# Output scatters twelve groups behind the gathers, one batch of x[dst] moved to the first stage, a third keep buffer

### What does this kernel compute?

```python
h = jnp.maximum(_layernorm(x), 0.0)
x = x + L0(h)      # twice: segment_sum((h @ W)[src], dst) + b, relu in between
h = jnp.maximum(_layernorm(x), 0.0)
x = x + L1(h)      # per edge: concat(h[dst], h[src], e) @ W_pre; mean, min, max, std per dst; three scalings; W_post; W_lin
```

### Which lines change?

The diff below is nearly whole. The order of GpSimd's indirect DMAs changes: the first stage gathers 20 batches of x[dst] instead of 19, no batch is gathered inside the third stage, and group g is scattered after `own(g+12)` instead of `own(g+9)`. The output rows now use all three `xdrow` buffers (12 groups instead of 8), and the semaphores of `xd_gathered` and `xs_gathered` also serve the scatters and the gathers of the third stage. The mask of the second stage has three buffers instead of two.

```diff
--- before.py
+++ after.py
@@ -30,13 +30,16 @@
 W = D + 1
 
 NXA, NXL = 12, 6
-EARLY = EB - 6
-BETWEEN = (EB - 6, EB - 5, EB - 1)
-AFTER = (EB - 4, EB - 3)
-STARTING = EB - 2
-TURN = (*range(EARLY), *BETWEEN, *AFTER, STARTING)
-XS_N, XD_N, XB_N, Y_N, X2_N, R2_N, O_N = 3, 4, 3, 12, 7, 6, 8
-SCATTER = 9
+EARLY = EB - 5
+BETWEEN = (EB - 5, EB - 4, EB - 1)
+AFTER = (EB - 3, EB - 2)
+TURN = (*range(EARLY), *BETWEEN, *AFTER)
+XS_N, XD_N, XB_N, X2_N, R2_N = 3, 4, 3, 7, 6
+KP_N = 3
+Y_N = XS_N * BATCH
+O_N = 3 * BATCH
+SCATTER = 12
+RUN = 1
 assert N == (NB - 1) * ROWS + NTAIL * BT and E == (G - 1) * GROUP + ETAIL * TILES
 STEPS = 2 * G
 BASE, END = 16512, 229368
@@ -47,6 +50,16 @@
 
     at = TURN.index(n)
     return sum(groups_in(TURN[t]) * TILES for t in range(at % 3, at, 3))
+
+
+def all_ends(k):
+
+    return sum(groups_in(n) * TILES for n in TURN[k::3])
+
+
+def all_sources(n):
+
+    return TILES * sum(groups_in(bq % EB) > n % BATCH for bq in range(n // BATCH, 2 * EB, XS_N))
 
 
 def groups_in(batch):
@@ -181,7 +194,7 @@
         a1 = Room(nc, shared, END)
         XS = [a1(f"XS{n}", [P, BT, W]) for n in range(XS_N)]
         XD = [a1(f"XD{n}", [P, BT, D]) for n in range(XD_N)]
-        kp = [a1(f"kp{n}", [D, ROWS], BF16) for n in range(2)]
+        kp = [a1(f"kp{n}", [D, ROWS], BF16) for n in range(KP_N)]
         parts = [a1(f"parts{n}", [P, 2 * TILES, 6]) for n in range(2)]
         mv = [a1(f"mv{n}", [P, 2 * TILES, 2]) for n in range(2)]
         h8 = [a1(f"h8{n}", [P, 2 * TILES, D]) for n in range(2)]
@@ -206,7 +219,7 @@
         m2 = [a2(f"m2_{n}", [P, TILES, D]) for n in range(2)]
         var = [a2(f"var_{n}", [P, TILES, D]) for n in range(2)]
         t0, t1, t2 = (a2(f"t{n}_3", [P, TILES, D]) for n in range(3))
-        o_rows = [xdrow[1 + n // 4][:, TILES * (n % 4):TILES * (n % 4) + TILES, :] for n in range(O_N)]
+        o_rows = [xdrow[n // BATCH][:, TILES * (n % BATCH):TILES * (n % BATCH) + TILES, :] for n in range(O_N)]
 
 
         a3 = Room(nc, max(a0.at, a1.at, a2.at), END)
@@ -259,17 +272,19 @@
         s_tab, s_tabpe, s_slot = sem("row_sums"), sem("row_sums_ranked"), sem("slot_columns")
         s_copied = sem("node_rows_copied")
         xa_loaded, xl_loaded, xa_stored = sem("xa_loaded"), sems("xl_loaded", NXL), sems("xa_stored", NXA)
-        xd_gathered, xd_stored = sems("xd_gathered", 3), sems("xd_stored", 3)
+        xd_gathered, xd_stored = sems("xd_gathered_results_scattered", 3), sems("xd_stored", 3)
+        results_scattered = xd_gathered
         s_dv, s_pe, s_ac = sem("setup_vector"), sem("setup_products"), sem("setup_scalar")
         s_def, s_wrow, s_wready = sem("defaults_stored"), sem("weight_rows_moved"), sem("setup_links")
         s_masks, s_maskst = sem("masks_ready"), sem("masks_stored")
         s_deg, s_degT = sem("degree_rows"), sem("degree_rows_turned")
         s_done0 = sem("first_stage_done")
 
-        xs_gathered = [sems(f"xs_gathered{n}", BATCH) for n in range(XS_N)]
+        xs_gathered = [sems(f"xs_gathered_own{n}", BATCH) for n in range(XS_N)]
+        hop2_gathered = [t for n in range(XS_N) for t in xs_gathered[n]]
         xs_stored, xd_loaded, out_stored1 = sems("xs_stored", XS_N), sems("node_rows_loaded", XD_N), sems(
             "node_rows_stored", XD_N)
-        kp_loaded, hop_stored = sems("keep_loaded", 2), sems("hop_stored", 2)
+        kp_loaded, hop_stored = sems("keep_loaded", KP_N), sems("hop_stored", 2)
         biased, halves_ready, moments_ready, std_ready, inverted, recips, h_ready = (sem(t) for t in (
             "biased", "halves_ready", "moments_ready", "std_ready", "inverted", "recips", "h_ready"))
         transposed, dT_ready, scanned, hop_product, dense_product, hop_ready, dense_ready = (
@@ -278,7 +293,6 @@
 
         xb_loaded, ec_loaded, mk_loaded = sems("batch_loaded", XB_N), sems("edge_attr_loaded", 2), sems(
             "masks_loaded", 2)
-        hop2_gathered, out_stored3 = sems("hop2_gathered", Y_N), sems("out_stored", O_N)
         summed, halves_ready3, moments_ready3, std_ready3, inverted3, recips3, h_ready3 = (sem(t + "_3") for t in (
             "summed", "halves_ready", "moments_ready", "std_ready", "inverted", "recips", "h_ready"))
         catT_done, hdT_done, catT_ready, hdT_ready, msg_done, ext_done, sums_in, sums_scanned, extremes_scanned = (
@@ -401,11 +415,11 @@
 
             def load_keep(bq):
                 m = groups_in(bq % EB) * GROUP
-                if bq >= 2:
-                    hold(scanned, last_step(bq - 2) + 1)
+                if bq >= KP_N:
+                    hold(scanned, last_step(bq - KP_N) + 1)
                 at = (bq % EB) * ROWS
-                sp.dma_start(kp[bq % 2][:, 0:m], masks_d[0:1, at:at + m].to_broadcast([D, m])).then_inc(
-                    kp_loaded[bq % 2], 16)
+                sp.dma_start(kp[bq % KP_N][:, 0:m], masks_d[0:1, at:at + m].to_broadcast([D, m])).then_inc(
+                    kp_loaded[bq % KP_N], 16)
 
             def save_sources(b):
                 n = groups_in(b)
@@ -461,8 +475,8 @@
                 v = masks_d.rearrange("(o m) e -> o m e", o=1)[:, :, b * ROWS:b * ROWS + m]
                 sp.dma_start(masks[k][:, :, 0:m], v.to_broadcast([P, 2, m])).then_inc(mk_loaded[k], 16)
 
-            load_keep(0)
-            load_keep(1)
+            for bq in range(KP_N):
+                load_keep(bq)
             for nb in range(XD_N):
                 load_nodes(nb)
 
@@ -470,8 +484,8 @@
                 for bq in range(2 * EB):
                     if I == last_step(bq) + 4:
                         save_hop(bq)
-                        if bq + 2 < 2 * EB:
-                            load_keep(bq + 2)
+                        if bq + KP_N < 2 * EB:
+                            load_keep(bq + KP_N)
                     if bq < EB and I == last_step(bq):
                         save_sources(bq)
                 nb, q = divmod(I - 7, BATCH)
@@ -505,8 +519,6 @@
             for b in range(XB_N):
                 load_own3(b)
             for b in range(2, EB):
-                if b == 3:
-                    save_ends(STARTING)
                 if b + 1 == EARLY:
                     for n in range(3):
                         sp.wait_ge(xd_stored[n], 16 * len(range(n, EB, 3)))
@@ -516,8 +528,8 @@
                     load_own3(b + 1)
                 load_edges3(b)
                 load_masks3(b)
-            for n in range(O_N):
-                sp.wait_ge(out_stored3[n], 64 * len(range(n, G, O_N)))
+            for k in range(3):
+                sp.wait_ge(results_scattered[k], 16 * all_ends(k) + 64 * sum(groups_in(b) for b in range(k, EB, 3)))
 
 
         @block.gpsimd
@@ -605,17 +617,18 @@
                 pool.wait_ge(out_ready, g + 1)
                 settle(pool)
                 for k in range(TILES):
-                    scatter(out, sidx_i[:, k, g:g + 1], o_rows[g % O_N][:, k, :], out_stored3[g % O_N])
-
-            for g in range(G + SCATTER):
-                if g < G:
-                    own(g)
-                if g == SCATTER:
-                    ends(STARTING)
+                    scatter(out, sidx_i[:, k, g:g + 1], o_rows[g % O_N][:, k, :], results_scattered[g // BATCH % 3])
+
+            for g0 in range(0, G + SCATTER, RUN):
+                for g in range(g0, g0 + RUN):
+                    if g < G:
+                        own(g)
+                if g0 == SCATTER:
                     for n in range(XD_N):
                         pool.wait_ge(out_stored1[n], 16 * len(range(n, NB, XD_N)))
-                if g >= SCATTER:
-                    results(g - SCATTER)
+                for g in range(g0 - SCATTER, g0 - SCATTER + RUN):
+                    if 0 <= g < G:
+                        results(g)
 
 
         @block.tensor
@@ -1188,11 +1201,11 @@
             def scan(J):
                 bq, q = edge_batch(J)
                 dve.wait_ge(transposed, J + 1)
-                dve.wait_ge(kp_loaded[bq % 2], 16 * (bq // 2 + 1))
+                dve.wait_ge(kp_loaded[bq % KP_N], 16 * (bq // KP_N + 1))
                 need(dve, scanned, J)
                 need(dve, hop_product, J - 1)
                 state = S[1 - J % 2][0:D, GROUP - 1:GROUP] if J % G else 0.0
-                V.tensor_tensor_scan(S[J % 2][0:D, :], kp[bq % 2][:, q * GROUP:(q + 1) * GROUP], pT[J % 2][0:D, :], state,
+                V.tensor_tensor_scan(S[J % 2][0:D, :], kp[bq % KP_N][:, q * GROUP:(q + 1) * GROUP], pT[J % 2][0:D, :], state,
                                      ALU.mult, ALU.add).then_inc(scanned, 1)
 
             def node_results(J):
@@ -1231,7 +1244,7 @@
                 part = slice(q * TILES, (q + 1) * TILES)
                 dve.wait_ge(xb_loaded[b % XB_N], 48 * (b // XB_N + 1))
                 V.tensor_tensor(x2[i % X2_N][:, TILES:, :], XDb[b % XB_N][:, part, :], HB[b % XB_N][:, part, :], ALU.add)
-                dve.wait_ge(hop2_gathered[i % Y_N], 64 * (i // Y_N + 1))
```

(10 more changed lines are left out.)

### What does the profiler show before the change?

One profiled execution on the slowest core, in us unless ns is written; L12 is line 12 of the kernel. 1 busy time (PEld: TensorE's weight loads), 2 busy tenths in 40 slices (PEclk: granted clock), 3 DMA queues, 4 the chain that ended last, 5 costly groups with the idle time before them and its releaser, 6 DMA issues.

```text
span 2527.2 us, 36666 instructions
## 1 busy us (share of the span) xinstructions
PE 1990.0 (79%) x8910; PEld 1516.7 (60%) x8910; DVE 1666.9 (66%) x7418; ACT 1286.8 (51%) x3671; POOL 1900.4 (75%) x1969
## 2 busy tenths in 40 slices
PE   3999104999999938874899958979888888888886
PEld 1222103777777726754778846767766766676675
DVE  5999314777777725533566647867777777777774
ACT  0000333677777724432445537767666666666662
POOL 7777776777777777777777777777777777777775
PEclk9999555555555555555555558999999999999998
DMA  6422994555444445899977765443434344444320
GB/s 136 127 54 56 361 390 116 146 151 149 140 140 140 142 122 93 136 138 98 109 130 136 116 125 109 107 104 94 116 82 115 82 115 86 112 97 108 79 35 15
DMA packets 234288, 310.23 MB, mean 123 GB/s; under 512 B 118646, under 2 KB 161821, under 8 KB 234076
## 3 DMA queue, kind: packets, MB, share of 16 engines
q1 hardware_dynamic: 134144, 194.46, 23.4%
q0 software_dynamic: 62720, 61.82, 23.1%
q10 hardware_dynamic: 37212, 51.61, 6.0%
HBM read 194.23 MB, written 116.23 MB: 123 GB/s over the span
## 4 chain that ended last, share of the span: by engine, by line
POOL 38%; PE 18%; issue 14%; DMA 12%; DVE 10%; ACT 4%; SPq 2%; ACTq 1%; POOLq 1%; DVEq 0%
POOL out_dram L542 13%; POOL Y L538 13%; PE ps L627 12%; POOL XS L538 10%; DMA kp<-masks_d 6%; DVE hot_hi L1021 5%; PE ps L710 3%; DVE hot_lo L1020 2%; POOL xdrow L538 2%; ACT h L865 2%; DMA XS<-xaug_d,src_i 1%; DMA xl<-in_x_dram 1%; PE ps L712 1%; ACTq L843 1%; ACT xa L826 1%
## 5 line engine op out<-in xcount | busy, mean ns | idle before, releaser
L542 POOL DMA_INDIRECT out_dram<-xdrow,sidx_i x392 | 387.5, 989 | 127.3 <-issue 117.0
L538 POOL DMA_INDIRECT Y<-hop,slots_i x392 | 382.6, 976 | 119.4 <-issue 118.8
L538 POOL DMA_INDIRECT XS<-xaug_d,src_i x392 | 374.3, 955 | 125.8 <-issue 122.1
L538 POOL DMA_INDIRECT XS<-hop,slots_i x392 | 374.9, 956 | 123.5 <-issue 115.7
L538 POOL DMA_INDIRECT xdrow<-in_x_dram,dst_i x360 | 348.2, 967 | 109.7 <-issue 109.1
L627 PE MATMUL ps<-w,S 65*128 65x64 f32 x1568 | 383.0, 426 | 48.7 <-DVE S L1195 48.7
L627 PEld LDWEIGHTS ps<-w,S 65*128 65x128 f32 x1568 | 385.0, 330 | 50.8 <-DVE S L1195 50.7
L1195 DVE TENSOR_TENSOR_SCAN S<-kp,S,ps 64x512 f32<-64x512 bf16 x194 | 244.7, 1261 | 218.3 <-PE ps L712 129.0
L865 ACT ACTIVATE h<-XD,shift,rstd 128x64 f32<-128x64 f32 x784 | 278.7, 428 | 0.0
L627 PE MATMUL ps<-f_xn,r 128*128 128x192 f32 x784 | 259.1, 412 | 4.0 <-DVE t L1297 3.3
L627 PE MATMUL ps<-w_pair,dT 128*128 128x128 f32 x784 | 239.5, 461 | 0.0
(11 more groups left out here) (227 smaller groups left out, 4067.6 us busy)
## 6 DMA issues: line engine op xcount, KB each, us to landing
xaug_d<-xa ACTq DMA_DIRECT2D x48, 520.0 KB, 11.3
XD<-in_x_dram SPq DMA_DIRECT2D x48, 512.0 KB, 5.3
hop<-zb SPq DMA_DIRECT2D x48, 512.0 KB, 3.5
out_dram<-XD SPq DMA_DIRECT2D x48, 512.0 KB, 5.6
masks<-masks_d SPq DMA_DIRECT2D x24, 1024.0 KB, 6.6
xl<-in_x_dram ACTq DMA_DIRECT2D x36, 512.0 KB, 10.1
xsrc_d<-XS SPq DMA_DIRECT2D x24, 520.0 KB, 5.0
XSb<-xsrc_d SPq DMA_DIRECT2D x24, 520.0 KB
```

The costliest lines, as they stand in the source:

```text
L538: pool.indirect_dma_start(dest, None, table, bass.IndirectOffsetOnAxis(ap=index.bitcast(U32), axis=0)).then_inc(done, 16)
L542: pool.indirect_dma_start(table, bass.IndirectOffsetOnAxis(ap=index.bitcast(U32), axis=0), source, None, bounds_check=N - 1, oob_is_err=Fa ...
```

### How long did it take before?

| what | value |
|---|---|
| time, median of 3 executions | 2528.85 us (2524.47 to 2533.13) |
| the profiled execution: its own time | 2529.16 us |
| the profiled execution: its span | 2527.2 us |
| GpSimd (POOL) busy | 1900.4 us, 75% of the span, 1969 instructions |
| TensorE (PE) busy | 1990.0 us, 79% |
| VectorE (DVE) busy | 1666.9 us, 66% |
| mean granted clock of TensorE | 0.73 of full speed |

### What did the forecast say?

GpSimd's queue of indirect DMAs was taken to bound the kernel from end to end. Tail -7.9 us, third keep buffer -3.9 us and late first output row +2 us were summed to -10 us: 2519 us, range 2511 to 2526.

### Faster or slower?

Run time stayed within half a per cent, down by 0.43%.

The changed kernel takes 2519.89 us, median of 20 executions (2515.42 to 2525.8), against 2531.03 us for the kernel before in 20 executions (2522.71 to 2538.94). The ratio is 0.9957, 95% interval 0.9948 to 0.9966: faster by 0.43%, about 11 us. The profiled executions agree: the span goes from 2527.2 to 2516.2 us.

What follows compares the result with a forecast made beforehand.

Steps and rivals of the forecast that it cites:

- GpSimd bounds the kernel and only its waits can be won: Whole kernel: GpSimd's indirect DMAs are only reordered, none removed, and a moved gather costs there what it saved.
- The tail: End of the third stage: thirteen groups of scatters behind the last gather remove the waits for VectorE's output rows, -7.9 us.
- The gap of 5.44 us ahead of the first source gather: Before the first source gather: ends by issue, not the copy of x; left uncounted, small chance the extra batch hides it.
- The third keep buffer: Hop gathers: TensorE stays close behind them, so GpSimd's waits for it go, -3.9 us net of 12 times 0.30.
- The first output row would come 2 us late for a lag of twelve: Third stage: first output row ready 62.5 us after the first gather, twelve groups take only 60, +2 us.
- The slow way to the end: Third stage: TensorE's granted clock stays low, results come late, GpSimd waits; 2545 us; slower by over 0.3%: 0.07.

### Why the prediction held in its total, and which step missed

The main cause of the measured 11 us (ratio 0.9957, 95% interval 0.9948 to 0.9966) is GpSimd's tail, 7.9 of the 10.7 us by which its last scatter ends earlier. GpSimd issues 1960 indirect DMAs nearly without a pause and sets the end. Before, only ten groups of scatters stood behind its last gather, and the last of them waited for VectorE's output rows, 7.9 us in all. With thirteen groups behind it nothing waits. The lag alone, put into the kernel before, took 2522.29 us against 2530.73 us, 8.4 us by medians; its ratio is put at 0.9959 (0.9944 to 0.9974), where the medians alone give 0.9967. In the changed kernel, with the lag cut back to nine groups near the end, the ratio went from 0.9957 to 0.9985 (0.9971 to 0.9998).

The steps of the forecast of 2519 us (a change of -10 us against 2528.85 us; timed in the same comparison the kernel before took 2531.03 us and the changed kernel 2519.89 us), one by one:

- GpSimd bounds the kernel and only its waits can be won. This held: 1969 instructions before and after, and the gaps changed by -15.5 us. What the step left out is that the busy time itself can move. It was 4.7 us longer after.
- The tail, forecast at -7.9 us. This held in mechanism and size. 7.9 us of gaps are gone, and the same gaps came back within 0.1 us when the tail alone was undone.
- The gap of 5.44 us ahead of the first source gather "ends by issue and not at the copy of x", hence worth nothing. This step failed. VectorE waits on the same semaphores and was released at 396.9 us by the last store of the copy, 0.6 us ahead of GpSimd; the same 0.6 us lie between the two in both other traces that have the gap. The extra batch covers that time, and 6.3 us of gaps went. With the batch gathered after the hop gathers, in the changed kernel, they were back, at 5.3 us. Little of it reached the span: with the batch early it was 1.3 us shorter (2517.5 and 2516.2 us), and the two can't be told apart by time, 0.9961 and 0.9957.
- The third keep buffer, forecast at -3.9 us. The gaps of 4.1 us in the hop gathers went, but a gap of 2.8 us came up ahead of the first gather of the third stage, as that gather needs the last store of hop rows, ScalarE wrote those rows only at 1491.3 us and the store landed at 1493.9 us. The net in the profiled pair is -1.3 us, if the new gap is booked here; it could be booked to the batch as well, since no such gap stood there with the batch gathered late. The term was mis-sized because the stall moved: VectorE's 84.7 us of waits for the mask became waits for other transfers, and from first scan to last TensorE and VectorE took 1054.0 us before and 1052.4 us after. Other executions scatter around this: this time was 1050.2 and 1052.9 us in two further kernels with two buffers, and 1043.7, 1045.0 and 1047.9 us in three with three. GpSimd's gaps in the hop gathers and ahead of the third stage sum to 4.1, 2.7 and 6.0 us in the kernels with two buffers and to 2.8, 1.2, 1.6 and 1.7 us in those with three. So the traces put the buffer at 2 to 3 us on average, instead of 3.9. The time doesn't show even that: with the third buffer alone taken out of the changed kernel the ratio was 0.9947 (0.9928 to 0.9967), not above the 0.9957 with it.
- The first output row would come 2 us late for a lag of twelve. This was miscounted. The first scatter follows thirteen groups of gathers, not twelve; it started at 1560.2 us, 65.5 us after the first gather of the stage, when its row had been made at 1557.8 us. It did not wait. With a lag of nine groups throughout the changed kernel it waited 8.6 us.
- The slow way to the end, TensorE's clock staying at its low level into the third stage, did not happen. In the first 60 us of the third stage the granted clock was 0.65 of full speed before and 0.63 after, in the next 60 us 1.00 in both; over the whole span it was 0.730 and 0.729.

So the total was right partly by luck, because errors cancelled. Two gains sized at -3.9 and 0 us were -1.3 and -6.3 us, the loss sized at +2 us was 0, and 4.7 us of busy time that nobody had forecast filled the rest: -7.9 - 6.3 - 1.3 + 4.7 = -10.8 us.

What stays open: why GpSimd was busy longer. The scatters took 390.6 us instead of 387.5 (996 ns each instead of 989), the gathers the rest. GpSimd's busy time is 1900.4, 1902.9 and 1902.3 us in the three profiled kernels with 19 early batches and 1905.1, 1907.2, 1905.5 and 1904.7 us in the four with 20, one execution each. In the pair that differs in the early batch alone it is 1902.3 and 1905.1 us. If that is no chance, the earlier batch gives back in longer instructions about half of the 6.3 us that it gains in waits, and this would fit that it can't be seen in the time. It was only seen, not tested.

### What carries over to other kernels?

Where one in-order queue issues everything and hardly waits, list its gaps beyond the usual distance and ask for each what other work in the same queue could stand in it. Independent work belongs behind the last instruction that others depend on: here thirteen groups of scatters cover the latency of the last gather and ten did not. Taking filler out of one place opens a wait there, so a moved batch and a longer lag have to be judged together. And where a gap is put down to "issue" just behind explicit waits, look for another engine that waits on the same semaphores before calling it free of a cause.

### What did the hardware show that was not expected?

A third buffer for a transfer did not end the stall that this transfer's wait had shown. Between 1100 and 1300 us the mean busy share of the DMA engines is 0.93 to 0.95 in each 40 us of the changed kernel. Most of that is GpSimd's own gathers of hop rows. The DMA queues in this stretch (packets, MB, share of 16 engines' time):

```profile
q0 software_dynamic: 5155, 5.29, 68.3%
q1 hardware_dynamic: 9166, 17.55, 25.3%
```

The first queue is that of the indirect DMAs (in the whole run it has 62720 packets, 32 for each of the 1960); all transfers that SyncE issues, the first loads for the third stage among them, take a quarter. The wait of 84.8 us in 6 pieces for the mask, with two buffers in the changed kernel, turned into 53.5 us for the hop rows' stores and 37.2 us for the nodes' loads.

Sharing semaphores between stages showed no cost on the queue: the scatters of the changed kernel follow each other at the same 0.30 us. Nor does it explain their longer 996 ns: with the same sharing and a lag of nine groups they took 989 ns each, as before. The Trainium skill (DMA: Bandwidth & Descriptors, "Why a DMA increments its semaphore by 16 and not by 1") warns that with two DMAs in flight on one semaphore an intermediate count doesn't tell which has landed. That bears on this change, which waits only for counts that take in everything issued on that semaphore up to then; no run here tried another count.
